# Gated cross-attention block on eight cores: transfers issued without a wait, row scores in pairs of 64 rows, a shorter gate chain, the second gate moved into the values

## The chip, the cores and the metric

The kernel runs on all 8 cores of one Trainium2 chip, each core with its own half of one batch entry and no exchange between cores. The metric is the device time in microseconds of the slowest core, lower is better. In the text, TensorE is the matmul engine, VectorE and ScalarE evaluate and copy, GpSimd is the fourth compute engine, and SyncE's queue issues most of the loads. Granted clock is what the profile lists as the share of TensorE's full clock.

## The reference

Two gated cross-attention layers, each followed by a gated feed-forward part; x is 4 x 512 x 128, the context 4 x 154 x 128. Cut to what matters:

```python
x = x + tanh(g_xattn[0]) * L0_xattn(layernorm(x), ctx, ctx, mask, Wq, Wk, Wv, Wu, bu)   # 16 heads of 8, masked softmax
x = x + tanh(g_ffn[0])   * L0_ffn(layernorm(x), Wg, W1, W2)                             # 8 experts, top 2
x = x + tanh(g_xattn[1]) * L1_xattn(layernorm(x), ctx, Wq, bq, Wk, bk, Wv, bv, Wr, br)
x = x + tanh(g_ffn[1])   * L1_ffn(layernorm(x), kernel, input_scale, kernel_scale, bias)

# L0_ffn: h = silu(x @ W1[e]);  y = h @ W2[e];  combine = top-2 softmax weights of x @ Wg;  out = sum_e combine_e * y_e
# L1_xattn: Q = x@Wq+bq; K = y@Wk+bk; V = y@Wv+bv; K_hat = cos(K@Wr+br); softmax(Q @ K_hat^T) @ V
# L1_ffn: round x and the kernel to float8_e4m3, multiply in float32, add the bias in bfloat16
```

## The kernel before

Each core has 256 tokens, as two tiles of 128 rows (s = 0 and 1). Everything stays on the core; there is one pass, with no loop over blocks that don't fit. Per tile the work runs through: layer norm, queries (four groups of four heads, `queries`), row scores and their maxima (`row_scores` on TensorE, `row_max` on VectorE), transposed scores, exponentials and weighted values (`scores`, `exponentials`, `weighted_v`), projection, layer norm, gate logits and top 2 (`gate_logits`, `top2`, `expert_weights`), eight experts (`up`, `silu`, `down`, `add_experts`), the second attention (`turn_x2`, `s1`, `second_probs`, `turn_p1`, `o1`), layer norm, rounding to 8 bits and the last product (`quantize`, `y1`).

What needs no tokens is worked out once: the keys of the first attention, spread into a block diagonal `kdiag` (`keys`, `key_rows`, `key_blocks`: head j of a group lies on rows 32j to 32j+31), the values (`values`), and for the second attention the features of the context (`context_features`, "kc"; then "z", "zred", "khat", "wqk") and its values `v1` (`second_values`, "v1").

The order of work is written out by hand: the table `ORDER` lists for each engine the steps in the order in which that engine issues them, as name:tile:part. Steps of different engines are tied by semaphores alone. An engine is in order, so a step that waits holds up every step behind it. Loads are issued by two queues: ScalarE's issues `ctx_wk` (context, constants, key weights) and `w_first` (identity, query and value weights); SyncE's issues x, the mask, and then, behind a wait for the landing of both, a 0.5 KB row with the bias of the second values, `w_ctx`, `w_rest`, the two expert weights (1 MB each) and the last kernel.

A row score in `row_scores` is four matmuls: for each half i of a group, 128 rows of `qst` against 308 columns of `kdiag`, and the mask bias through an identity. Each half has a PSUM bank of its own. VectorE takes the maxima of both halves at once, from one of two pairs of banks, so row score g waits for the maximum of g-2.

## Time and profile before

| | |
|---|---|
| median of 3 runs | 65.19 us (64.11 to 65.19) |
| profiled execution: its own time | 64.69 us |
| span of its slowest core (core 6) | 62.7 us |
| spans of all cores | 59.6 to 62.7 us |
| busy on core 6: TensorE, VectorE, ScalarE, GpSimd | 78%, 70%, 41%, 31% |
| chain of waits by engine: TensorE, VectorE, DMA | 52%, 21%, 13% |

The profiled execution's time is 2.0 us more than the span: that lies around the instructions. The chain of waits is followed back from the last instruction, and its shares say where the time of the span is set; a busy share alone does not. Matmuls in float32 are listed as two records each, those in 16 bits as one.

### The profile page before, as it was taken

What the parts mean: (1) busy time and instruction counts of PE and PEld (TensorE: products, weight loads), DVE (VectorE), ACT (ScalarE), POOL (GpSimd) and SP (SyncE); (2) the same over time, 40 slices, a digit from 0 to 9 for tenths busy, and PEclk for the clock granted to TensorE, in tenths of its full rate; (3) what the DMA queues carried; (4) which work ended last, traced back from release to release, by engine and by line L of the source; (5) the groups of instructions that cost most, each with busy time, mean ns of one, the idle gap of its engine ahead of it and who ended that gap; (6) DMA issues with size and microseconds to landing.
All of it is one profiled execution on the core that took longest, in us unless ns stands there. A gap on an engine that the chain in (4) does not pass through costs nothing.

```text
span 62.7 us, 1443 instructions; the slowest of 8 cores (59.6 to 62.7 us)
## 1 busy us (share of the span) xinstructions
PE 49.0 (78%) x538; PEld 36.9 (59%) x538; DVE 43.7 (70%) x137; ACT 25.8 (41%) x61; POOL 19.5 (31%) x47
## 2 busy tenths in 40 slices
PE   5999706979998999999989999999999634704200
PEld 1335506967664765766769979999998411501000
DVE  3652741597885899589368999888846897656970
ACT  0931150902948085755487407065693215000000
POOL 6944000680298984000300030007300060037300
PEclk9999999999999999999999999998888899555555
DMA  0781369899700000000000000000000000000011
GB/s 0 198 164 46 25 122 277 261 251 382 313 6 10 0 0 0 10 0 0 10 0 10 0 0 0 0 10 0 0 0 0 0 0 0 0 0 0 0 42 42
DMA packets 1592, 3.42 MB, mean 55 GB/s; under 512 B 177, under 2 KB 1330, under 8 KB 1330
## 3 DMA queue, kind: packets, MB, share of 16 engines
q1 hardware_dynamic: 1298, 2.99, 17.0%
q10 hardware_dynamic: 288, 0.35, 2.1%
q8 instruction: 4, 0.07, 0.4%
q14 instruction: 2, 0.02, 0.1%
HBM read 3.20 MB, written 0.13 MB: 53 GB/s over the span
## 4 chain that ended last, share of the span: by engine, by line
PE 52%; DVE 21%; DMA 13%; issue 4%; ACT 2%; POOL 2%; SPq 1%; DVEq 0%
PE ps L1003 10%; PE ps L939 8%; DMA mask_sb<-mask 7%; DMA ctxw_sb<-w_ctx 6%; PE ps L907 4%; PE ps L873 4%; PE ps L874 3%; PE ps L1031 3%; PE ps L912 3%; DVE kdiag L627 2%; PE ps L985 2%; PE ps L987 2%; PE ps L986 2%; POOL rstd L354 2%; DVE inv_sum L675 2%
## 5 line engine op out<-in xcount | busy, mean ns | idle before, releaser
L354 POOL TENSOR_TENSOR rstd<-var_e,half_neg 128x1 f32<-128x1 f32 (+1 forms) x7 | 4.1, 582 | 27.8 <-DVE var_e L593 27.8
L1003 PE MATMUL ps<-w_sb,h_sb 128*128 128x128 f32 x64 | 8.9, 296 | 0.0
L1003 PEld LDWEIGHTS ps<-w_sb,h_sb 128*128 128x128 f32 x64 | 8.1, 204 | 0.2
L519 ACT ACTIVATE probs<-ps 128x512 f32<-128x512 f32 x10 | 5.7, 597 | 6.0 <-PE ps L912 4.6
L656 DVE TENSOR_REDUCE neg_max<-ps 128x4 f16<-128x616 f32 x8 | 6.3, 804 | 1.7 <-PE ps L874 1.7
L544 ACT ACTIVATE h_sb<-ps 128x512 f32<-128x512 f32 x8 | 4.7, 597 | 5.9 <-PE ps L987 5.9
L725 DVE SCALAR_TENSOR_TENSOR acc<-ps,wx,acc 128x128 f32<-128x128 f32 x14 | 4.9, 349 | 1.9 <-PE ps L1003 1.5
L1052 PE MATMUL ps<-const-float32-0.0 128*128 128x512 bf16 x14 | 5.4, 567 | 0.8 <-PEq L1128 0.8
L987 PE MATMUL ps<-xn_hi,w_lo 128*128 128x128 f16 x32 | 5.9, 224 | 0.0
L985 PE MATMUL ps<-xn_hi,w_hi 128*128 128x128 f16 x32 | 5.9, 224 | 0.0
L986 PE MATMUL ps<-xn_lo,w_hi 128*128 128x128 f16 x32 | 5.9, 224 | 0.0
L873 PE MATMUL ps<-kdiag,qst 128*128 128x308 f16 x16 | 4.4, 293 | 0.5 <-DVE kdiag L627 0.4
L874 PE MATMUL ps<-bias_st,identb 128*128 128x308 bf16 x16 | 4.4, 293 | 0.0
L1052 PEld LDWEIGHTS ps<-const-float32-0.0 128*128 128x128 bf16 x14 | 1.8, 134 | 3.9 <-issue 3.7
L494 ACT ACTIVATE w_hi<-w_sb 128x512 f16<-128x512 f32 x4 | 2.4, 625 | 2.7 <-DMA w_sb<-w 2.7
L939 PE MATMUL ps<-probs,v_col 128*32 128x128 f32 x64 | 3.3, 282 | 0.0
L650 DVE SCALAR_TENSOR_TENSOR qst<-q_hi,ctx_wk_sb,ps 128x256 f16<-128x256 f16 (+1 forms) x3 | 1.7, 569 | 2.3 <-ACT q_hi L504 2.3
L1037 PE MATMUL ps<-identb,xb 128*128 128x128 bf16 x2 | 0.5, 260 | 3.5 <-DVE xb L597 3.5
L986 PEld LDWEIGHTS ps<-xn_lo,w_hi 128*128 128x128 f16 x32 | 3.2, 100 | 0.1
L985 PEld LDWEIGHTS ps<-xn_hi,w_hi 128*128 128x128 f16 x32 | 3.2, 100 | 0.0
L987 PEld LDWEIGHTS ps<-xn_hi,w_lo 128*128 128x128 f16 x32 | 3.2, 100 | 0.0
L939 PE MATMUL ps<-probs,one_col 128*32 128x128 f32 x64 | 3.2, 273 | 0.0
(179 smaller groups left out, 117.0 us busy)
## 6 DMA issues: line engine op xcount, KB each, us to landing
w_sb<-w SPq DMA_DIRECT2D x2, 1024.0 KB, 9.1
rest_sb<-w_rest SPq DMA_DIRECT2D x1, 199.5 KB, 4.5
ctxw_sb<-w_ctx SPq DMA_DIRECT2D x1, 193.0 KB, 3.6
first_sb<-w_first ACTq DMA_DIRECT2D x1, 192.0 KB, 4.8
mask_sb<-mask SPq DMA_DIRECT2D x1, 154.0 KB, 4.6
ctx_wk_sb<-ctx_wk ACTq DMA_DIRECT2D x1, 148.5 KB, 3.1
x_sb<-x SPq DMA_DIRECT2D x1, 128.0 KB, 2.9
out<-x SPq DMA_DIRECT2D x2, 64.0 KB, 1.5
```

Source lines behind the costliest of these rows:

```text
L354: nc.gpsimd.tensor_tensor(rstd[:, n, t], var_e[:, n, t], half_neg[:, t], ALU.pow).then_inc(rstd_ready[s], 1)
L519: nc.scalar.activation(probs[:, s, u, :], bank(SCB + n % 2), ACT.Exp).then_inc(probs_ready, 1)
L656: nc.vector.tensor_reduce(neg_max[:, s, g, :].rearrange("p (j r) -> p j r", r=ROWS)[:, :, MROW], quarters(ROWB + 2 * (g % 2)), X, ALU.max, ...
L725: nc.vector.scalar_tensor_tensor(out=acc[:, s, e % 2, :], in0=ps[:, DOWNB[v % 2], D * (e % 2):D * (e % 2) + D], scalar=wx[:, s, e:e + 1], ...
L873: nc.tensor.matmul(o, qst[:, s, g, :], kdiag[:, g, 2 * i:2 * i + 2, :], start=True, stop=False)
L874: last = nc.tensor.matmul(o, identb[:, :], bias_st[:, s, :].unsqueeze(1).broadcast_to([P, 2, T]), start=False, stop=True)
L939: last = nc.tensor.matmul(o[r, P * part:P * part + P], v, probs[:, s, u, P * j:P * j + P], start=(u == 0 and part == 0), stop=(u == NG and ...
L985: nc.tensor.matmul(o, w1_hi[:, f, :], xn_hi[:, s, :], start=True, stop=False)
L986: nc.tensor.matmul(o, w1_hi[:, f, :], xn_lo[:, s, :], start=False, stop=False)
L987: last = nc.tensor.matmul(o, w1_lo[:, f, :], xn_hi[:, s, :], start=False, stop=True)
L1003: last = nc.tensor.matmul(ps[:, DOWNB[v % 2], D * (e % 2):D * (e % 2) + D], h_sb[:, s, 2 * e + c, :], w2_sb[:, 2 * e + c, :], start=(c == ...
L1052: nc.tensor.matmul(bank(idle), zero.broadcast_to([P, P]), zero.broadcast_to([P, 4 * P]), start=True, stop=True)
```

## The change

- SyncE no longer waits for x and the mask before it issues the other loads. The row with the bias `bv1` and its load are gone; `bv1` is now replicated to 128 rows in `w_rest`, which grows by 64 KB.
- `row_scores`: the two matmuls with `kdiag` take only the 64 rows on which their half of the block diagonal is not zero (rows 0 to 63, rows 64 to 127). They are issued one behind the other, then the two bias matmuls.
- `second_values`: the two matmuls that added `bv1` are gone. The step has semaphores of its own, and stands behind the first attention. ScalarE copies the values times the gate, and GpSimd adds the gated bias (`value_bias`). `inverse_sums` no longer multiplies by the gate. `turn_x2` waits for the copy, `o1` for the sum.
- `expert_weights`: one instruction makes both weights, one compares both indices, one multiplies; the cast of the indices is gone.
- `over` on GpSimd is made with a second multiplication by 1.
- `ORDER`: steps are listed in another order on all four engines. On TensorE "kc" moves from ahead of the queries to behind the first row score, and "v1" and "wqk" stand directly behind the turn of the first tile's normalized rows; on ScalarE "w_up" (high parts of the expert weights) moves behind the first exponentials, and "khat" ahead of "xn1_t"; on VectorE the low parts "w_lo" move back by one to a few steps and "w_fp8" moves ahead to the first tile's projection.

```diff
             sp.dma_start(mask_sb[:, :, :].rearrange("p s t -> p (s t)"), mask[:, :]).then_inc(mask_in, 16)
-            sp.wait_ge(x_in, 16)
-            sp.wait_ge(mask_in, 16)
-            sp.dma_start(rows_sb[:, :], w_rows[:, :]).then_inc(rows_in, 16)
             sp.dma_start(ctxw_sb[:, :], w_ctx[:, :]).then_inc(ctxw_in, 16)
...
+
+            def value_bias(*_):
+                pool.wait_ge(gates_set, 1)
+                settled(nc.gpsimd.tensor_scalar(g_bv[:, :], w_r("bv1"), gates[:, 2:3], None, ALU.mult))
+                pool.wait_ge(v1_copied, 1)
+                nc.gpsimd.tensor_tensor(v1[0:TH, :, :], v1[0:TH, :, :],
+                                        g_bv[0:TH, :].unsqueeze(1).broadcast_to([TH, 2, D]), ALU.add
+                                        ).then_inc(v1_ready, 1)
...
+            def second_values(*_):
+                act.wait_ge(v1_mm, 1)
+                act.wait_ge(gates_set, 1)
             nc.scalar.activation(v1[0:TH, :, :],
-                                     ps[0:TH, VB, 2 * P:2 * P + 2 * D].rearrange("p (c d) -> p c d", d=D), ACT.Copy
-                                     ).then_inc(v_ready, 1)
+                                     ps[0:TH, VB, 2 * P:2 * P + 2 * D].rearrange("p (c d) -> p c d", d=D), ACT.Copy,
+                                     scale=gates[0:TH, 2:3]).then_inc(v1_copied, 1)
...
             def expert_weights(s, _):
 
-                settled(nc.vector.max_index(top_i[:, s, :], top8[:, s, :], logits[:, s, :]))
-                settled(nc.vector.tensor_copy(top_f[:, s, :], top_i[:, s, 0:2]))
+                nc.vector.max_index(top_i[:, s, :], top8[:, s, :], logits[:, s, :])
                 dve.wait_ge(th_ready[s], 1)
                 dve.wait_ge(gates_set, 2)
-                nc.vector.tensor_scalar(gw[:, s, 0:1], th[:, s:s + 1], 1.0, half_gate[:, 0:1], ALU.add, ALU.mult)
-                settled(nc.vector.tensor_scalar(gw[:, s, 1:2], th[:, s:s + 1], 1.0, half_gate[:, 1:2],
-                                                ALU.subtract, ALU.mult))
-                for k in range(2):
-                    last = nc.vector.tensor_scalar(pick[:, s, k, :], cst("iota"), top_f[:, s, k:k + 1],
-                                                   gw[:, s, k:k + 1], ALU.is_equal, ALU.mult)
-                settled(last)
-                settled(nc.vector.tensor_tensor(wx[:, s, :], pick[:, s, 0, :], pick[:, s, 1, :], ALU.add))
+                settled(nc.vector.scalar_tensor_tensor(out=gw[:, s, :], in0=half_gate[:, 2:4], scalar=th[:, s:s + 1],
+                                                       in1=half_gate[:, 0:2], op0=ALU.mult, op1=ALU.add))
+                settled(nc.vector.tensor_tensor(pick[:, s, :, :], cst("iota").unsqueeze(1).broadcast_to([P, 2, E_N]),
+                                                top_i[:, s, 0:2].unsqueeze(2).broadcast_to([P, 2, E_N]), ALU.is_equal))
+                settled(nc.vector.tensor_tensor(picked[:, s, :, :], pick[:, s, :, :],
+                                                gw[:, s, :].unsqueeze(2).broadcast_to([P, 2, E_N]), ALU.mult))
+                settled(nc.vector.tensor_tensor(wx[:, s, :], picked[:, s, 0, :], picked[:, s, 1, :], ALU.add))
...
-                settled(nc.vector.tensor_scalar(r1g[:, s:s + 1], r1[:, s:s + 1], gates[:, 2:3], None, ALU.mult))
...
             def second_values(*_):
                 pe.wait_ge(ctxw_in, 16)
-                pe.wait_ge(rows_in, 16)
-                pe.wait_ge(ones_set, 1)
+                pe.wait_ge(probs_ready, UNITS * ST)
                 for c in range(2):
-                    o = ps[0:TH, VB, 2 * P + D * c:2 * P + D * c + D]
-                    nc.tensor.matmul(o, ones_row[:, 0:TH], row("bv1"), start=True, stop=False)
-                    last = nc.tensor.matmul(o, ctx_sb[:, TH * c:TH * c + TH], w_c("wv1"), start=False, stop=True)
-                last.then_inc(v_mm, 1)
+                    last = nc.tensor.matmul(ps[0:TH, VB, 2 * P + D * c:2 * P + D * c + D],
+                                            ctx_sb[:, TH * c:TH * c + TH], w_c("wv1"), start=True, stop=True)
+                last.then_inc(v1_mm, 1)
...
+                half = P // 2
+                o = quarters(ROWB + 2 * (g % 2))
                 for i in range(2):
-                    o = quarters(ROWB + 2 * (g % 2))[:, 2 * i:2 * i + 2, :]
-                    nc.tensor.matmul(o, qst[:, s, g, :], kdiag[:, g, 2 * i:2 * i + 2, :], start=True, stop=False)
-                    last = nc.tensor.matmul(o, identb[:, :], bias_st[:, s, :].unsqueeze(1).broadcast_to([P, 2, T]),
+                    r = slice(half * i, half * i + half)
+                    nc.tensor.matmul(o[:, 2 * i:2 * i + 2, :], qst[r, s, g, :], kdiag[r, g, 2 * i:2 * i + 2, :],
+                                     start=True, stop=False)
+                for i in range(2):
+                    last = nc.tensor.matmul(o[:, 2 * i:2 * i + 2, :], identb[:, :],
+                                            bias_st[:, s, :].unsqueeze(1).broadcast_to([P, 2, T]),
                                             start=False, stop=True)
                 last.then_inc(row_mm[s], 1)
...
 "tensor":
-                warm:7:14 kx xn0_t kc q xn0_t:1 q:0:1 vx q:1 row z row:0:1 cen v1 max row:0:2 row:0:3 sc sc:0:1
+                warm:7:14 kx xn0_t vx xn0_t:1 q q:0:1 q:1 row kc row:0:1 z row:0:2 cen max row:0:3 sc sc:0:1
```

At the front TensorE stands as follows before: keys, turned rows of tile 0, "kc" (L842), then the queries (L835) and values (L809, L812), and the first row scores.

```order
L801 MATMUL ps<-ctx_wk_sb,wk_x 128x154 x4
L828 MATMUL ps<-first_sb,xn 128x128
L842 MATMUL ps<-ctx_wk_sb,ctxw_sb 128x154
L835 MATMUL ps<-xn_t,wq_x 128x128 x2
L828 MATMUL ps<-first_sb,xn 128x128
L835 MATMUL ps<-xn_t,wq_x 128x128 x2
L809 MATMUL ps<-first_sb,ctx_wk_sb 128x128
L812 MATMUL ps<-first_sb,ctx_rest 128x32 x4
L835 MATMUL ps<-xn_t,wq_x 128x128 x4
L873 MATMUL ps<-kdiag,qst 128x2x154
```

In the changed kernel:

```order
L802 MATMUL ps<-ctx_wk_sb,wk_x 128x154 x4
L828 MATMUL ps<-first_sb,xn 128x128
L810 MATMUL ps<-first_sb,ctx_wk_sb 128x128
L813 MATMUL ps<-first_sb,ctx_rest 128x32 x4
L828 MATMUL ps<-first_sb,xn 128x128
L835 MATMUL ps<-xn_t,wq_x 128x128 x8
L875 MATMUL ps<-kdiag,qst 128x2x154 x2
L878 MATMUL ps<-bias_st,identb 128x2x154 x2
```

The context features (L842) are no longer ahead of the queries, and the values are. The 64-row pair (L875) precedes the two bias matmuls (L878).

At the end of the first attention TensorE has before: the last weighted values of tile 1 (L939), with the turn of tile 0's normalized rows (L962) inside, then the gate logits.

```order
L939 MATMUL ps<-probs,v_col 32x128 x4
L939 MATMUL ps<-probs,one_col 32x128 x4
L962 MATMUL ps<-first_sb,xn 128x128
L939 MATMUL ps<-probs,vrest_col 32x128 x4
L939 MATMUL ps<-probs,onerest_col 32x128 x4
L968 MATMUL ps<-wg_hi,xn_hi 128x8
L969 MATMUL ps<-wg_lo,xn_hi 128x8
L970 MATMUL ps<-wg_hi,xn_lo 128x8
```

In the changed kernel:

```order
L944 MATMUL ps<-probs,v_col 32x128 x4
L944 MATMUL ps<-probs,one_col 32x128 x4
L944 MATMUL ps<-probs,vrest_col 32x128 x4
L944 MATMUL ps<-probs,onerest_col 32x128 x4
L967 MATMUL ps<-first_sb,xn 128x128
L821 MATMUL ps<-ctxw_sb,ctx_wk_sb 77x128 x2
L960 MATMUL ps<-khat,wq_c 128x154
L961 MATMUL ps<-khat,rest_sb 128x154
L990 MATMUL ps<-xn_hi,w_hi 128x128
```

The turn (L967) stands behind all weighted values (L944), and the second values (L821) and "wqk" (L960, L961) stand between it and the first expert matmul (L990).

ScalarE at the same place, before: the last exponentials, the copy of the turned rows (`xn_hi`), the table load and the cosine (`khat`).

```order
L519 ACTIVATE probs<-ps 128x512 x7
L534 ACTIVATE xn_hi<-ps 128x128
L523 ACT_TABLE_LOAD
L523 ACTIVATE scratch<-gates 128x1
L525 ACTIVATE khat<-z_in 128x154
```

In the changed kernel:

```order
L523 ACTIVATE probs<-ps 128x512 x2
L527 ACT_TABLE_LOAD
L527 ACTIVATE scratch<-gates 128x1
L529 ACTIVATE khat<-z_in 128x154
L538 ACTIVATE xn_hi<-ps 128x128
```

The table load and the cosine have moved ahead of the copy.

## Rows read from the trace of the kernel before

**Rows 1.** Timeline of core 6 to the first row scores: start us, us, engine, line, operation [idle before].
```profile
5.82 0.32 DVE L633 TENSOR_SCALAR kept<-mask_sb 128x308 bf16<-128x308 int32 x1 [1.11 <-DMA mask_sb<-mask]
6.01 1.21 PE L801 MATMUL ps<-ctx_wk_sb,wk_x 128*128 128x154 f32 x8
6.95 0.60 DVE L597 TENSOR_SCALAR xn<-x_sb,mv,rstd_q 128x128 f32<-128x128 f32 x2
...
8.75 0.86 DVE L612 SCALAR_TENSOR_TENSOR k_st<-k_hi,ctx_wk_sb,ps 128x616 f16<-128x616 f16 x1 [1.20 <-ACT k_hi L443]
9.89 0.53 PE L842 MATMUL ps<-ctx_wk_sb,ctxw_sb 128*128 128x154 f32 x2 [2.15 <-DMA ctxw_sb<-w_ctx]
...
11.48 0.98 PE L812 MATMUL ps<-first_sb,ctx_rest 128*128 128x32 f32 x8
...
12.00 1.53 DVE L627 COPY kdiag<-k_st 32x616 f16<-32x616 f16 x4
...
12.30 1.14 PE L835 MATMUL ps<-xn_t,wq_x 128*128 128x128 f32 x8
...
13.79 0.29 PE L873 MATMUL ps<-kdiag,qst 128*128 128x308 f16 x1 [0.36 <-DVE kdiag L627]
```

**Rows 2.** Timeline of core 7: its mask, and its first row score.
```profile
4.68 0.31 DVE L633 TENSOR_SCALAR kept<-mask_sb 128x308 bf16<-128x308 int32 x1
...
11.78 0.29 PE L873 MATMUL ps<-kdiag,qst 128*128 128x308 f16 x1 [0.22 <-DVE kdiag L627]
```

**Rows 3.** The page: DMA rates in 40 slices, and two transfers, KB, us to landing.
```profile
GB/s 0 198 164 46 25 122 277 261 251 382 313 6 10 0 0 0 10 0 0 10 0 10 0 0 0 0 10 0 0 0 0 0 0 0 0 0 0 0 42 42
...
rest_sb<-w_rest SPq DMA_DIRECT2D x1, 199.5 KB, 4.5
...
kern_all<-kern SPq DMA_DIRECT2D x1, 64.0 KB, 9.7
```

**Rows 4.** Timeline of core 6, TensorE: the second values, up to the first turned maxima.
```profile
15.41 0.44 PE L821 MATMUL ps<-rows_sb,ones_row 1*77 1x128 f32 x2
...
16.80 0.28 PE L889 MATMUL ps<-ident,neg_max 128*128 128x128 f16 x2
```

**Rows 5.** Chain of waits, a matmul of a row score: start us, us that count.
```profile
14.21 0.13 PE ps L873
```

**Rows 6.** Timeline of core 6, TensorE: rest scores, then plain scores.
```profile
24.39 0.39 PE L907 MATMUL ps<-identb,bias_rest 128*128 128x512 bf16 x1
24.70 0.41 PE L916 MATMUL ps<-qst,kdiag 128*26 128x128 f16 x16
25.04 0.39 PE L907 MATMUL ps<-identb,bias_st 128*128 128x512 bf16 x1
25.27 0.39 PE L912 MATMUL ps<-qst,kdiag 128*128 128x128 f16 x4
```

**Rows 7.** Timeline of core 6, VectorE: two row maxima, and the reciprocal of the sums.
```profile
14.51 1.59 DVE L656 TENSOR_REDUCE neg_max<-ps 128x4 f16<-128x616 f32 x2 [0.47 <-PE ps L874]
...
26.85 0.96 DVE L675 RECIPROCAL inv_sum<-ps 128x128 f32<-128x128 f32 x1 [0.15 <-PE ps L939]
```

**Rows 8.** Timeline of core 6, TensorE: the last weighted values of the first attention.
```profile
31.73 0.40 PE L939 MATMUL ps<-probs,onerest_col 128*32 128x128 f32 x8
```

**Rows 9.** Busy time in one stretch: PE, PEld, DVE, ACT, POOL (instructions), granted clock, DMA.
```profile
38.00:48.40 10.40, 10.40 (x115) 10.25 (x112) 8.21 (x35) 5.79 (x14) 1.82 (x4) 0.89 0.01 2
```

**Rows 10.** Timeline of core 6, ScalarE: the function table before the cosine.
```profile
31.89 1.28 ACT L523 ACT_TABLE_LOAD   x1
```

**Rows 11.** Timeline of core 6, VectorE: the second gate in the tail.
```profile
54.10 0.21 DVE L755 TENSOR_SCALAR r1g<-r,gates 128x1 f32<-128x1 f32 x1
54.72 0.35 DVE L759 SCALAR_TENSOR_TENSOR x<-ps,r1g,acc 128x128 f32<-128x128 f32 x1 [0.40 <-PE ps L1031]
```

**Rows 12.** Spans and granted clocks of two cores.
```profile
core 0: 61.3 us, clock 0.932
core 6: 62.7 us, clock 0.901
```

More of the change, by code:

```diff
@@ L51, with flamingo_half @@
 CTX_COLS, CTX_N = columns([("wk1", P), ("wr1", P), ("wv1", P), ("bk1", 1), ("br1", 1)])
-REST_COLS, REST_N = columns([("wu0", P), ("bu0", P), ("wq1", P), ("bq1", 1), ("wg", E_N), ("g", 4), ("s", 2)])
-ROW_COLS, ROW_N = columns([("bv1", P)])
+REST_COLS, REST_N = columns([("wu0", P), ("bu0", P), ("wq1", P), ("bq1", 1), ("wg", E_N), ("g", 4), ("s", 2), ("bv1", P)])
 CONST_COLS, CONST_N = columns([("iota", E_N), ("one", 1), ("k_part", 1), ("q_part", 1), ("own_group", NG)])
-def flamingo_half(nc, x, ctx_wk, mask, w_first, w_ctx, w_rest, w_rows, w1, w2, kern, out):
+def flamingo_half(nc, x, ctx_wk, mask, w_first, w_ctx, w_rest, w1, w2, kern, out):
     D = P
@@ L294, in flamingo_half @@
             "scalar": listed("""
-                wk wq xn0_t kx xn0_t:1 q kc idents q:0:1 w_up q:1 z gates cen vhi sc sc:0:1 w_up:0:1 sc:0:2
-                w_up:0:2 w_up:0:3 sc:0:3 sc:0:4 sc:1 sc:1:1 sc:1:2 sc:1:3 sc:1:4 xn1_t khat gate up up:0:1 up:0:2
-                xn1_t:1 up:0:3 up:1 gate:1 x2_t wqk up:1:1 up:1:2 up:1:3 s1 p1_t x2_t:1 s1:1 p1_t:1
+                wk wq kx xn0_t idents xn0_t:1 vhi q q:0:1 gates kc q:1 z cen sc w_up sc:0:1 w_up:0:1 sc:0:2
+                sc:0:3 sc:0:4 w_up:0:2 sc:1 sc:1:1 sc:1:2 w_up:0:3 sc:1:3 sc:1:4 khat xn1_t up up:0:1 v1 gate
+                up:0:2 xn1_t:1 up:0:3 gate:1 up:1 wqk up:1:1 x2_t up:1:2 up:1:3 s1 p1_t x2_t:1 s1:1 p1_t:1
                 """),
             "gpsimd": listed("""
-                early sums norm0 w_gate bias centre x_bu bias:1 zred bias_r norm1 norm1:1 norm2 w_fp8 norm2:1
-                norm3 norm3:1 xq xq:1
+                sums early norm0 bias centre x_bu bias:1 w_gate bias_r zred norm1 norm1:1 norm2 v1 w_fp8 norm2:1
+                norm3 xq norm3:1 xq:1
                 """),
@@ L566, in _ @@
             nc.scalar.activation(scratch[:, :], half_neg[:, 0:1], ACT.Exp)
-            run("scalar", {"wk": key_weights, "wq": query_weights0, "kx": keys, "idents": identities, "xn0_t": copy_xn0, "q": queries, "vhi": values,
+            run("scalar", {"wk": key_weights, "wq": query_weights0, "kx": keys, "idents": identities, "xn0_t": copy_xn0, "q": queries, "vhi": values, "v1": second_values,
                  "cen": centred_weights,
@@ L1092 @@
         "wr1": a["L1_xattn_Wr"], "bq1": a["L1_xattn_bq"].reshape(P, 1), "bk1": a["L1_xattn_bk"].reshape(P, 1),
-        "br1": a["L1_xattn_br"].reshape(P, 1), "bv1": a["L1_xattn_bv"].reshape(1, P),
+        "br1": a["L1_xattn_br"].reshape(P, 1), "bv1": rows(a["L1_xattn_bv"]),
     }
```

62 lines of the change are left out of this document (30 added, 32 removed).

## The prediction

> **What bounds the kernel now.** I read the chain of waits first, then the timeline of the slowest core (core 6) engine by engine, then the same places on the other cores. Until 13.79 us no row score runs, and the reader is to see in [rows 1] why. The mask has landed by 5.82; VectorE makes the normalized rows by 7.55; TensorE has multiplied the keys by 7.22. Then TensorE stands still for 2.15 us, because the step "kc" (L842) is next in its order and waits for `w_ctx`, which SyncE issued only when the mask had landed. The queries, the values and tile 1's queries all lie behind it, and the first row score comes at 13.79, just behind the last block of `kdiag` [rows 1]. A core whose mask came at 4.68 had its first row score at 11.78 [rows 2].
>
> From there to the last weighted values, which end at 31.73 + 0.40 = 32.13 [rows 8], TensorE is the engine on the chain nearly throughout, with VectorE's row maxima (0.8 us each, eight of them, [rows 7]) close beside it. From 32.13 to the end of the experts' last `down` at about 48.4 TensorE is full: in the last 10.40 us of that it is busy 10.40 us [rows 9]. The tail, 14.3 us, is one chain from engine to engine with short instructions.
>
> **Front.** The change takes away the wait ahead of `w_ctx`, and moves "kc" behind the first row score. Either edit alone would take the 2.15 us away. What is late next is found by walking two engines forward from 7.22. TensorE: turn of tile 0 from 7.3 to 7.5, values about 1.05 us to 8.6 (0.98 for L812 and the start of L809 ahead of it), second turn 0.15, then the queries, 16 records in place of the 8 that take 1.14 [rows 1], so 2.25 us: 11.0. VectorE: the copy `k_hi` ends at about 8.0, since ScalarE now makes it first, `k_st` takes 0.86 and the four copies to `kdiag` 1.53 [rows 1], and the first `qst`, half a microsecond, now stands behind them: 11.0 again. The two paths meet, so row scores could start at 11.1. Core 7, whose mask was early, started at 11.78 waiting for `kdiag` [rows 2]. That is the bound on the other side, and I take a value near it, 11.6, since half a microsecond of delay on the mask is likely once 2.5 MB follow it into the same queue. **Front: 13.79 to 11.6, -2.2 us** (bounds -2.7 and -1.7). Cores with an early mask gain 0.2 to 0.9 only, but they are not the slowest.
>
> The other waits at the front are covered: `gates` on ScalarE now waits for `w_rest` at about 10.5. That load took 4.5 us from issue [rows 3], is issued 4.5 us earlier and grows by a third, so it should land at 7 to 8. Were it later than 10.5, "kc", "q:1" and "z" behind it on ScalarE would wait. The expert weights' first copy moves off the path of "q:1" and "z" as well.
>
> **Middle**, 13.79 to 32.13, 18.34 us. What leaves TensorE: the second values, 16.80 - 15.41 = 1.39 us [rows 4]. What comes: "kc", two records, 0.37 us from its start to that of the next, a part of the 0.53 in [rows 1]. The turn of the normalized rows leaves this stretch (0.3 us). VectorE's order puts two low-part steps and the scales ahead of the shift "max:1:1" and one low-part step ahead of the reciprocal of 0.96 us [rows 7], so the projection in TensorE's order waits for it, for about 0.5 us by the walk.
>
> Then the row scores. A matmul with 308 columns counts 0.13 us [rows 5]. If the two 64-row matmuls run side by side, eight row scores save 8 x 0.13 = 1.05 us. But TensorE goes from 128 rows to 64 and back once per row score. What a change of the array's division costs shows in [rows 6]: the bias matmul takes 0.31 us when 26-column matmuls follow (24.39 to 24.70) and 0.23 us when 128-column ones do (25.04 to 25.27), so 0.08 per change; the 16 small ones, at a quarter of 16 x 0.055 = 0.22, take 0.34 with the change behind them, so 0.12. Those are column divisions, and no row shows one by rows. With two such changes per row score it is 8 x (0.2 - 0.13) = +0.5 us, without any -1.05. I take the middle, -0.4, as parts of the changes may hide. **Middle: -1.4 + 0.4 - 0.3 + 0.5 - 0.4 = -1.2 us** (bounds -1.85 and -0.3).
>
> The Trainium skill, in TensorEngine Tiling (Array Packing), section Tiling Modes, says that changing the tiling mode drains TensorE, and that different tiles can run in parallel. By the first sentence the row scores would gain nothing, by the second they would save a quarter. [rows 6] agree with a drain for columns.
>
> **Late**, 32.13 to 48.4. TensorE is full here, so what is added counts whole: two matmuls of the second values, 1.39 / 4 = 0.35 us each, and the turn, 0.3, less about 0.25 us that it stood still before the gate logits. The cosine now runs ahead of the copy of the turned rows on ScalarE, with its table load of 1.28 us [rows 10]; the last exponential ends well over a microsecond ahead of the last weighted values in the new order, and the second values and "wqk" fill TensorE meanwhile, so I cost it at nothing; without that cover it would be about 1 us. The shorter gate chain saves VectorE two instructions and a settling wait per tile, but the end of this stretch is set by TensorE's work, so it brings nothing; it is cover for `down:0:1`, which must wait for the gap of the gate logits. The low part "w_lo:0:3" costs 0.7 us on VectorE, ahead of tile 1's projection, which delays tile 1's normalized rows; TensorE has `up:0:2`, `down` and `down:0:1` to do by then. **Late: +0.8 us** (+0.5 to +1.2).
>
> **Tail.** The product with the gate, 0.21 us, goes away, but VectorE sat idle for 0.40 us right behind it [rows 11]: nothing. The reciprocal of tile 0 now stands behind the last `down` additions, where VectorE is on the chain: +0.2. GpSimd's added bias for `o1` (about 1.4 us) comes right behind the second layer norm's deviation, some 5 us before `o1` needs it: nothing. **Tail: +0.2.**
>
> **Sum:** -2.2 - 1.2 + 0.8 + 0.2 = -2.4 us. The profiled execution took 64.69 us with a span of 62.7, so 2.0 us around it that stay: 64.69 - 2.4 = **62.3 us**, span 60.3. That execution lies between the lowest (64.11) and the median (65.19) of the runs. Core 6 is at a lower granted clock than core 0 (0.901 and 0.932) and 1.4 us longer [rows 12], with nearly the same front, so by the sum a core like core 0 would end at 58.9.
>
> **Rivals.**
>
> *Everything pays.* The mask is not delayed and the 64-row pairs run side by side with no cost for the changes. Front -2.7, middle -1.85, late and tail +1.0 less a little: -3.6, **61.1 us**. For it: the two walks meet at 11.0 without slack used. Against it: [rows 6]. Chance 0.14.
>
> *Taken back in the middle.* The front gains 1.7, but the changes of division cost their full 0.2 per row score, and row maxima and waits of the shifts set the pace (eight maxima are 6.4 us and can't shrink), so the middle gains 0.3 or nothing: -0.5 to -1.0, **63.9 us**. For it: in the middle three engines are close, and what TensorE saves may turn into waits for maxima. Against it: 1.39 us of matmuls certainly leave. Chance 0.19.
>
> *The early loads are late (slower).* x, context, the first weights and the mask move in the first 4.7 us at 164 to 198 GB/s, while the later, larger ones reached 382 [rows 3]; now 2.5 MB more are in flight behind them on every core at once. Each microsecond by which the mask comes after 5.8 moves the first row score by one, because the normalized rows wait for it. The sum of the other terms is -0.2, and the front's is -2.7 plus the delay. So from 2.9 us of delay on, a mask at 8.7, the kernel is slower, and at about 4.2 us by over 2%. If the queues gave each transfer an even share at some 260 GB/s, 3.2 MB would take 12 us and the mask would come at some 10: **66.0 us**. Against it: the last kernel is 64 KB, was issued last and took 9.7 us to land [rows 3], behind both expert weights, so one queue serves its transfers in turn, and the mask is ahead of the large ones. Chance 0.09.
>
> The Trainium skill, in DMA: Bandwidth & Descriptors, section Queues, rings and completion order, says that the two issuing queues share the same 16 engines in turn, and that a semaphore's increment lands only behind every earlier write of its engine. By that rule `w_first`, on ScalarE's queue, shares its last 38 KB with `w_ctx`, which is 0.2 us on a load with a microsecond of slack; no row of this trace shows the mask beside a large load.
>
> **How the numbers follow.** Forecast 0.58 at 62.3 (its own bounds 61.3 to 63.6), the first rival 0.14, the second 0.19, the third 0.09. The range 61.0 to 64.4 takes in the forecast's bounds and most of both neighbours, and leaves out the slow end. About 2% is what a measurement of this kernel can tell from no change, so faster means under 63.4: the first two cases except a sliver, 0.70; within 2%: 0.21; slower: 0.09.
>
> **What would show it.** TensorE's idle time before L842 gone; `w_ctx` landed by 7.5; kept at 5.8 to 6.5; first row score at 11.1 to 11.8 on core 6. Row scores: starts of the two 64-row matmuls less than 0.05 us apart if they run side by side, and gaps before the bias matmul if the change costs. First attention over at about 28.8. TensorE full from there for 17 us, with the second values inside. The prediction is wrong if the mask lands after 8, if VectorE's maxima show gaps that TensorE's waits for ScalarE explain, or if the copy of the turned rows ends more than 1.5 us after the last weighted values.

## The result, and the profile after

| | before | changed |
|---|---|---|
| median (lowest to highest) | 65.19 us (64.11 to 65.83) | 60.83 us (60.65 to 60.89) |
| ratio, with 95% interval | | 0.942 (0.932 to 0.951) |
| profiled execution, span | 64.69, 62.7 us (core 6) | 60.89, 58.9 us (core 7) |

The change is worth 3.8 us in the profiled executions, and 5.8% by the ratio, where 2.4 us were forecast. The median lies 0.2 us under the range's lower end; the ratio times 65.19 is 61.4. I cut both timelines of TensorE at four points: the first row score, the end of the first attention's last weighted values, the first turn of the second probabilities (tile 0's), and the last instruction. In the profiled execution of before, cores 4 to 7 had a lower granted clock than cores 0 to 3 (medians 0.903 and 0.931), so rows of a core 0 stand beside those of the slowest cores.

| us | front | middle | late | tail |
|---|---|---|---|---|
| before, core 6 | 13.79 | 18.34 | 16.09 | 14.48 |
| before, core 0 | 13.57 | 18.52 | 15.32 | 13.89 |
| changed, core 7 | 11.62 | 16.84 | 15.94 | 14.50 |
| changed, core 0 | 10.57 | 16.84 | 15.93 | 13.66 |
| forecast of the difference | -2.2 | -1.2 | +0.8 | +0.2 |
| core 6 to core 7 | -2.2 | -1.5 | -0.15 | 0.0 |

The middle and the late stretch take 16.84 and 15.93 us on all eight cores, to 0.02 us. The late stretch of before took 15.31 us on six cores. On core 6 it took 16.09, with the granted clock of 0.89 that [rows 9] list for its last 10 us; the changed kernel's core 7 has 1.00 there (columns as in [rows 9]):

```profile
28.46:44.40 15.94, 15.48 (x182) 15.03 (x183) 12.16 (x48) 8.94 (x22) 3.46 (x7) 1.00 0.01 3
```

So the late stretch is really 0.62 us longer, and 0.78 of the 3.8 us is a granted clock that the slowest core of the one profile had and that of the other had not. The forecast took the clock of core 6 to stay.

**Front.** Timeline of core 7, the slowest, to set beside [rows 1, 2]:

```profile
4.57 0.32 DVE L637 TENSOR_SCALAR kept<-mask_sb 128x308 bf16<-128x308 int32 x1
...
6.69 1.21 PE L802 MATMUL ps<-ctx_wk_sb,wk_x 128*128 128x154 f32 x8
...
9.09 2.02 PE L835 MATMUL ps<-xn_t,wq_x 128*128 128x128 f32 x16
...
9.70 1.34 DVE L631 COPY kdiag<-k_st 32x616 f16<-32x616 f16 x4
...
11.08 0.87 DVE L654 SCALAR_TENSOR_TENSOR qst<-q_hi,ctx_wk_sb,ps 128x256 f16<-128x256 f16 x2
...
11.62 0.30 PE L875 MATMUL ps<-kdiag,qst 64*128 64x308 f16 x2 [0.50 <-DVE qst L654]
```

TensorE goes from keys to queries without standing, and VectorE's `qst` is the last thing that the row score waits for. That is the walk of the forecast. Here the start is set by the end of the keys (7.90); on core 4 it is set by the mask, behind which SyncE's next loads now follow without a wait:

```profile
6.94 0.32 DVE L637 TENSOR_SCALAR kept<-mask_sb 128x308 bf16<-128x308 int32 x1 [2.20 <-DMA mask_sb<-mask]
...
8.61 0.30 PE L828 MATMUL ps<-first_sb,xn 128*128 128x128 f32 x1 [1.62 <-DVE xn L601]
...
11.85 0.30 PE L875 MATMUL ps<-kdiag,qst 64*128 64x308 f16 x2
```

On all eight cores the first row score comes at the later of two times: 3.7 us after the end of the keys (cores 0, 3, 5, 6, 7), or 4.9 us after the mask is in use (cores 1, 2, 4). The mask was used at 4.5 to 6.9 us over the cores, against 4.5 to 6.0 before. The page's DMA rows, to set beside [rows 3] (KB, us to landing):

```profile
rest_sb<-w_rest SPq DMA_DIRECT2D x1, 263.5 KB, 5.7
...
mask_sb<-mask SPq DMA_DIRECT2D x1, 154.0 KB, 3.3
```

`w_rest` takes 1.2 us longer than before, with a third more to move, and "gates" on ScalarE still has it in time.

**Middle.** Timeline of core 7, TensorE: one row score, with the turned maxima ahead of it and a plain score's bias behind.

```profile
14.28 0.28 PE L894 MATMUL ps<-ident,neg_max 128*128 128x128 f16 x2
14.49 0.30 PE L875 MATMUL ps<-kdiag,qst 64*128 64x308 f16 x2
14.73 0.43 PE L878 MATMUL ps<-bias_st,identb 128*128 128x308 bf16 x2
15.00 0.38 PE L912 MATMUL ps<-identb,bias_st 128*128 128x512 bf16 x1
```

The 64-row matmuls do run side by side: the row of both (x2) is 0.30 us long, as one alone is (0.29), where the two bias matmuls, one behind the other, have 0.43. But from the pair's start to the next it is 0.24, not 0.13, and the two turned maxima ahead, which take 0.11 when no change follows (third experiment), now take 0.21. So a row score pays about 0.1 on the way into the 64-row division and 0.1 on the way out, and saves 0.13.

The Trainium skill, TensorEngine Tiling (Array Packing), section Key Properties, says that changing the mode drains TensorE and that different tiles may run in parallel. The trace agrees with both sentences: 0.1 us at each change, and the pair in the time of one.

**Late.** TensorE, and ScalarE's table load, cosine and copy, at the end of the first attention on core 7. These answer to [rows 4, 8, 10].

```profile
28.07 0.39 PE L944 MATMUL ps<-probs,onerest_col 128*32 128x128 f32 x8
28.58 0.33 PE L967 MATMUL ps<-first_sb,xn 128*128 128x128 f32 x1
28.75 0.60 PE L821 MATMUL ps<-ctxw_sb,ctx_wk_sb 128*77 128x128 f32 x4
29.18 0.51 PE L960 MATMUL ps<-khat,wq_c 128*128 128x154 f32 x2
```

```profile
27.38 1.28 ACT L527 ACT_TABLE_LOAD   x1
...
28.79 0.32 ACT L529 ACTIVATE khat<-z_in 128x154 f32<-128x154 f32 x1
29.01 0.26 ACT L538 ACTIVATE xn_hi<-ps 128x128 f16<-128x128 f32 x1
```

The second values take 0.43 us, not 0.70. Before, the four matmuls used 1 row and 128 rows of the array in turn, at 0.35 each; the two that are left have one shape and take 0.22 each. The cosine and its table load fit in front of the copy, as forecast: the copy ends 0.8 us after the last weighted values.

### The profile page after: what moved, and what is told of

Its sections match the earlier page's. It is cut to its first block, busy times and chain, and to the rows that moved or that the text cites. A ratio compares the mean times of both kernels' runs of the same rounds, so it can differ in the third digit from the quotient of the medians.

```text
span 58.9 us, 1434 instructions; the slowest of 8 cores (57.0 to 58.9 us)
## 1 busy us (share of the span) xinstructions
PE 47.1 (80%) x534; PEld 34.8 (59%) x534; DVE 41.9 (71%) x131; ACT 26.4 (45%) x61; POOL 19.6 (33%) x48
## 3 DMA queue, kind: packets, MB, share of 16 engines
q1 hardware_dynamic: 1296, 3.05, 18.5%
## 4 chain that ended last, share of the span: by engine, by line
PE 57%; DVE 26%; ACT 7%; issue 4%; POOL 1%; DVEq 0%; ACTq 0%
PE ps L1008 13%; PE ps L1058 10%; PE ps L878 5%; DVE w_lo L623 3%; PE ps L875 3%; DVE inv_sum L679 3%; PE ps L990 3%; PE ps L991 3%; PE ps L992 3%; ACT L527 2%; DVE kdiag L631 2%; PE ps L1037 2%; ACT probs L523 2%; PE ps L944 2%; PE ps L917 2%
## 5 line engine op out<-in xcount | busy, mean ns | idle before, releaser
L1058 PE MATMUL ps<-const-float32-0.0 128*128 128x512 bf16 x14 | 6.1, 625 | 0.8 <-PEq L1133 0.8
L990 PE MATMUL ps<-xn_hi,w_hi 128*128 128x128 f16 x32 | 5.8, 219 | 0.0
L878 PE MATMUL ps<-bias_st,identb 128*128 128x308 bf16 x16 | 3.5, 298 | 0.0
L944 PE MATMUL ps<-probs,v_col 128*32 128x128 f32 x64 | 3.2, 277 | 0.0
L944 PE MATMUL ps<-probs,one_col 128*32 128x128 f32 x64 | 3.2, 272 | 0.0
L990 PEld LDWEIGHTS ps<-xn_hi,w_hi 128*128 128x128 f16 x32 | 3.1, 98 | 0.0
L917 PE MATMUL ps<-qst,kdiag 128*128 128x128 f16 x32 | 3.1, 219 | 0.0
L912 PE MATMUL ps<-identb,bias_st 128*128 128x512 bf16 x8 | 3.1, 382 | 0.0
L917 PEld LDWEIGHTS ps<-qst,kdiag 128*128 128x128 f16 x32 | 2.5, 98 | 1.0
## 6 DMA issues: line engine op xcount, KB each, us to landing
ctx_wk_sb<-ctx_wk ACTq DMA_DIRECT2D x1, 148.5 KB, 3.0
```

Source lines behind the costliest of these rows:

```text
L878: last = nc.tensor.matmul(o[:, 2 * i:2 * i + 2, :], identb[:, :], bias_st[:, s, :].unsqueeze(1).broadcast_to([P, 2, T]), start=False, stop ...
L917: last = nc.tensor.matmul(o[:, P * j:P * j + P], kdiag[:, u, j, 0:T0], qst[:, s, u, :], start=False, stop=(j == HG - 1), skip_group_check= ...
L944: last = nc.tensor.matmul(o[r, P * part:P * part + P], v, probs[:, s, u, P * j:P * j + P], start=(u == 0 and part == 0), stop=(u == NG and ...
L990: nc.tensor.matmul(o, w1_hi[:, f, :], xn_hi[:, s, :], start=True, stop=False)
L1058: nc.tensor.matmul(bank(idle), zero.broadcast_to([P, P]), zero.broadcast_to([P, 4 * P]), start=True, stop=True)
```

## The experiments

The first four ran on one chip, with the kernel before at 64.21 us median. The next four ran on another (65.19), and the last four on a third (65.34). Stages are in the order front (slowest core), middle, late.

**1. The changed kernel again** (no edit).

> The changed kernel again, as the control on this chip. Every theory expects 60.7 to 60.9 us and the same stages on its fast cores: 16.84 us from the first row score to the last weighted values, 15.9 us from there to the first turned second probabilities.

60.75 us, ratio 0.945 (0.935 to 0.955). Middle 16.84, late 15.92 on every core; the latest first row score at 11.95, the mask in use by 7.04. The stages repeat, the fronts of the cores don't.

**2. SyncE's wait put back.**

```diff
             sp.dma_start(mask_sb[:, :, :].rearrange("p s t -> p (s t)"), mask[:, :]).then_inc(mask_in, 16)
+            sp.wait_ge(x_in, 16)
+            sp.wait_ge(mask_in, 16)
             sp.dma_start(ctxw_sb[:, :], w_ctx[:, :]).then_inc(ctxw_in, 16)
```

> The changed kernel with SyncE's wait for x and the mask put back ahead of the large loads. Theory 1 (moving the context features made the front; the lift adds a little): the mask is back at 6.0 or earlier on every core instead of up to 6.9, but the gates on ScalarE wait for w_rest until about 11.2 instead of 10.5, and the context features, tile 1's queries and the cosine arguments behind them come later: 61.2 us, 0.4 slower. Theory 2 (the mask is what sets the slowest core's front): the first row score comes 0.5 us earlier on the slowest core, 60.3 us. Theory 3 (the lift made the front): the 2 us return, 63 us.

59.87 us (59.50 to 60.91), ratio 0.931 (0.918 to 0.943). The mask is in use by 5.69 on all cores and row scores start at 10.18 to 11.16, against 10.53 to 11.85. Timeline of core 2, where `w_rest` came latest:

```profile
5.59 0.32 DVE L639 TENSOR_SCALAR kept<-mask_sb 128x308 bf16<-128x308 int32 x1 [0.87 <-DMA mask_sb<-mask]
...
10.48 0.30 PE L877 MATMUL ps<-kdiag,qst 64*128 64x308 f16 x2
10.99 0.42 PE L844 MATMUL ps<-ctx_wk_sb,ctxw_sb 128*128 128x154 f32 x2
11.24 0.20 ACT L487 ACTIVATE gates<-rest_sb 128x4 f32<-128x4 f32 x1 [1.16 <-DMA rest_sb<-w_rest]
```

With "kc" behind the row score the wait costs TensorE nothing ahead of it; the 1.16 us of ScalarE became 0.14 us of the middle (16.98). So no gain of lifting the wait is left once the order is the new one. The slowest start came 0.7 us later without the wait, but not all of that is the mask: the keys ended by 7.46 here and by 7.90 in the changed kernel's profile, and 3.7 us behind 7.90 is 11.6 with or without the wait. By the medians it is 0.9 us, but the intervals of the ratios overlap. It has the lowest median of all versions.

**3. Row scores with 128 rows**, bias behind each, in the changed kernel.

```diff
-                half = P // 2
-                o = quarters(ROWB + 2 * (g % 2))
                 for i in range(2):
-                    r = slice(half * i, half * i + half)
-                    nc.tensor.matmul(o[:, 2 * i:2 * i + 2, :], qst[r, s, g, :], kdiag[r, g, 2 * i:2 * i + 2, :],
...
+                    o = quarters(ROWB + 2 * (g % 2))[:, 2 * i:2 * i + 2, :]
+                    nc.tensor.matmul(o, qst[:, s, g, :], kdiag[:, g, 2 * i:2 * i + 2, :], start=True, stop=False)
...
```

> The changed kernel with the row scores as before: 128 rows, each half's bias matmul behind it. Theory 1 (each change of the array's division costs 0.1 us, and TensorE's work sets the middle): a row score takes 0.52 us again instead of 0.61, the middle shrinks by up to 0.7 us, 60.2 us. Theory 2 (the row maxima and their waits set the middle): no change, 60.8. Theory 3 (as the prediction took it, pairs pay 0.4 us in all): 61.2.

60.53 us (60.37 to 61.53), no interval; middle 16.51 on all cores, late 15.92. The medians can't tell so little, the stage can: the row pairs cost 0.33 us, together with the order of the bias matmuls, which this edit puts back too. The same place on core 7's TensorE:

```profile
13.96 0.27 PE L889 MATMUL ps<-ident,neg_max 128*128 128x128 f16 x2
14.07 0.29 PE L873 MATMUL ps<-kdiag,qst 128*128 128x308 f16 x1
...
14.61 0.39 PE L907 MATMUL ps<-identb,bias_st 128*128 128x512 bf16 x1
```

From the turned maxima to the plain score's bias it is 0.65 us here (13.96 to 14.61) and 0.72 with pairs (14.28 to 15.00). Eight times 0.07 would be 0.56; the stage shows 0.33, so not every row score pays in full.

**4. The old gate chain** in the changed kernel (`expert_weights` and `half_gate` of before).

```diff
-                nc.vector.max_index(top_i[:, s, :], top8[:, s, :], logits[:, s, :])
+                settled(nc.vector.max_index(top_i[:, s, :], top8[:, s, :], logits[:, s, :]))
+                settled(nc.vector.tensor_copy(top_f[:, s, :], top_i[:, s, 0:2]))
...
```

> The changed kernel with the old gate chain (a cast, two weights apart, two picks). Theory 1 (TensorE is full in the late stretch and the chain is beside it): 0 to +0.1 us, 60.9. Theory 2 (the chain is on the path through the first additions and the second down): about 0.4 us per tile, the first at least in full, 61.2 to 61.6.

61.01 us, ratio 0.948 (0.936 to 0.961). Late 16.26 us on all cores, 0.34 more; middle unchanged. Core 7's VectorE in this kernel, from the copy of the logits to the weights and tile 1's normalized rows:

```profile
31.02 0.16 DVE L705 COPY logits<-ps 128x8 f32<-128x8 f32 x1
...
32.85 0.17 DVE L723 TENSOR_TENSOR wx<-pick 128x8 f32<-128x8 f32 x1
33.05 0.35 DVE L602 TENSOR_SCALAR xn<-x,mv,rstd 128x128 f32<-128x128 f32 x1
```

and in the changed kernel:

```profile
32.43 0.16 DVE L704 COPY logits<-ps 128x8 f32<-128x8 f32 x1
...
33.94 0.17 DVE L720 TENSOR_TENSOR wx<-picked 128x8 f32<-128x8 f32 x1
34.14 0.35 DVE L601 TENSOR_SCALAR xn<-x,mv,rstd 128x128 f32<-128x128 f32 x1
```

2.03 us against 1.71 until the normalized rows. They are turned by TensorE 6.40 us after the weighted values, not 6.10, and all behind them is later by that.

**5. The kernel before with SyncE's wait taken away.**

```diff
-            sp.wait_ge(x_in, 16)
-            sp.wait_ge(mask_in, 16)
             sp.dma_start(rows_sb[:, :], w_rows[:, :]).then_inc(rows_in, 16)
```

> The kernel before, with SyncE's wait for x and the mask gone and nothing else. Theory 1 (either the lift or the move of the context features takes the front's wait away, but the lift delays the mask on the slowest cores): w_ctx lands by about 7, the idle time ahead of L842 is gone, the mask lands up to 7.0 on some cores, first row score there at 12.5 to 13 instead of 13.4 to 14.2; the first expert weights land earlier, so the middle is at most 18.3 on all cores. Total -1.2 to -1.8 us. Theory 2 (the lift is worth nothing or harms): same or slower than before.

61.86 us, ratio 0.957 (0.947 to 0.967). Core 6, TensorE:

```profile
7.84 0.30 PE L826 MATMUL ps<-first_sb,xn 128*128 128x128 f32 x1
7.97 0.43 PE L840 MATMUL ps<-ctx_wk_sb,ctxw_sb 128*128 128x154 f32 x2
...
12.10 0.29 PE L871 MATMUL ps<-kdiag,qst 128*128 128x308 f16 x1 [0.26 <-DVE kdiag L625]
```

The 2.15 us are gone, row scores start at 11.35 to 12.11, and the middle shrinks too, from 18.34 to 19.76 down to 18.02 on all cores, as ScalarE's "w_up" waits 0.30 to 1.59 us for the first expert weights in place of 2.72 to 4.02, and starts at 11.2 to 12.4 in place of 13.4 to 15.6. This one edit of two lines is the larger part of the whole gain.

**6. The kernel before with "kc" moved behind the first row score**, on TensorE and ScalarE, loads held back.

```diff
 "tensor":
-                warm:7:14 kx xn0_t kc q xn0_t:1 q:0:1 vx q:1 row z row:0:1 ...
+                warm:7:14 kx xn0_t q xn0_t:1 q:0:1 vx q:1 row kc row:0:1 z ...
 "scalar":
-                wk wq xn0_t kx xn0_t:1 q kc idents q:0:1 w_up q:1 z ...
+                wk wq xn0_t kx xn0_t:1 q idents q:0:1 kc w_up q:1 z ...
```

> The kernel before, with the context features (L842 on TensorE, kz on ScalarE) moved behind the first row score and nothing else; the loads are still held back. Theory 1 (ScalarE waits next, at the high part of the expert weights that land at 15.2, with tile 1's queries and the cosine arguments behind it): the first row score comes at 11.5 on the slow cores, but the middle grows to 20 us or more, and the total gains 0.5 us or less. Theory 2 (nothing is late next): -2 us.

65.54 us, ratio 1.010 (0.995 to 1.025): no gain shown. Timelines of core 6, TensorE and GpSimd:

```profile
13.87 0.42 PE L873 MATMUL ps<-kdiag,qst 128*128 128x308 f16 x1 [2.66 <-POOL bias_st L387]
...
11.72 0.24 POOL L427 TENSOR_SCALAR wg_s<-rest_sb 128x8 f32<-128x8 f32 x1 [6.13 <-DMA rest_sb<-w_rest]
...
12.92 0.85 POOL L387 TENSOR_SCALAR bias_st<-kept,fill 128x154 bf16<-128x154 bf16 x1
```

GpSimd's step "w_gate" waits for `w_rest` ahead of the mask bias. TensorE's wait for `w_ctx` has turned into one, 2.66 us long, for that bias. On core 5, where the bias came in time, ScalarE was next:

```profile
15.58 0.63 ACT L494 ACTIVATE w_hi<-w_sb 128x512 f16<-128x512 f32 x1 [2.51 <-DMA w_sb<-w]
...
17.12 0.27 PE L889 MATMUL ps<-ident,neg_max 128*128 128x128 f16 x2 [1.76 <-ACT z_k L513]
```

**7. The same, with "w_up" behind the first exponentials.**

```diff
 "scalar":
-                ... q idents q:0:1 kc w_up q:1 z gates cen vhi sc sc:0:1 w_up:0:1 ...
+                ... q idents q:0:1 kc q:1 z gates cen vhi sc w_up sc:0:1 w_up:0:1 ...
```

> As the run with the context features moved, and the first high part of the expert weights on ScalarE moved behind the first exponentials as well; loads still held back. Theory 1: this frees tile 1's queries from the load, the middle is 18.4 us on every core, the first row score at 11.5: -2.2 us on the slowest core. Theory 2 (ScalarE's wait was covered): no better than with the context features moved alone.

65.94 us (64.16 to 66.78), no interval, so the 2.2 us that the first theory expected are not there. The middle is 18.57 on seven cores, so ScalarE's wait is gone. Core 6 still stood 2.27 us for the mask bias, until 13.46, and then its granted clock fell. Windows of core 6: busy PE, PEld, DVE, ACT, POOL, then granted clock:

```profile
12.00:14.00 2.00, 0.54 (x5) 0.47 (x6) 0.00 (x0) 0.00 (x0) 1.68 (x4) 1.00 0.96 262
14.00:16.00 2.00, 2.00 (x12) 1.51 (x10) 1.81 (x3) 1.01 (x3) 0.00 (x0) 0.69 0.99 402
16.00:18.00 2.00, 2.00 (x8) 0.99 (x6) 0.45 (x1) 0.80 (x5) 1.46 (x3) 0.50 0.32 118
18.00:20.00 2.00, 2.00 (x10) 1.40 (x10) 0.29 (x1) 0.71 (x3) 1.83 (x4) 0.50 0.00 0
```

0.50 is the lower level, 1.2 GHz. This core's middle took 21.62 us, 3.05 more than on its neighbours, behind 2.27 us in which TensorE stood. That the standing brought the fall is not shown: core 2 of the kernel before stood 2.34 us ahead of "kc" and was granted 1.00 behind it.

**8. A low part back ahead of tile 0's projection** in the changed kernel: "w_lo:0:3" ahead of "proj", "w_fp8" behind `down:0:1`, as before.

```diff
 "vector":
-                w_fp8 proj norm1 xn1 xn1_t attn:1 w_lo:0:3 proj:1 norm1:1 gate pick xn1:1 down xn1_t:1 down:0:1
-                down:0:2 gate:1 ...
+                w_lo:0:3 proj norm1 xn1 xn1_t attn:1 proj:1 norm1:1 gate pick xn1:1 down xn1_t:1 down:0:1
+                w_fp8 down:0:2 gate:1 ...
```

> The changed kernel with VectorE's last low part back ahead of tile 0's projection, and the rounding of the last kernel back behind the second expert additions, as before the change. Theory 1 (the low part of 0.7 us between tile 1's normalization and its projection lies on the path to the gate logits, as the gate chain does): the late stretch shrinks from 15.92 by 0.3 to 0.6 us. Theory 2 (TensorE is full there): 15.9, no change. The rounding, 1.45 us of VectorE among the additions, may hold up the additions: then 16 or more.

61.63 us, ratio 0.951 (0.936 to 0.966). Late 16.70 us, 0.78 more. On core 7 TensorE waits ahead of a `down` for `h_sb`, which ScalarE makes behind `th` of tile 1's gates, and `th` waits for VectorE's `gap`:

```profile
38.18 0.20 ACT L543 ACTIVATE th<-gap 128x1 f32<-128x1 f32 x1 [2.50 <-DVE gap L706]
...
38.92 1.16 PE L1008 MATMUL ps<-w_sb,h_sb 128*128 128x128 f32 x8 [0.56 <-ACT h_sb L548]
```

and the same wait in the changed kernel:

```profile
37.77 0.20 ACT L543 ACTIVATE th<-gap 128x1 f32<-128x1 f32 x1 [1.59 <-DVE gap L706]
```

The five rounding steps of "w_fp8" (35.57 to 36.94 on VectorE) now stand between the experts' additions and ahead of `gap`, and ScalarE and TensorE wait behind it. The edit moves two steps, and how much each costs was not run apart.

**9. Edits 2 and 3 together.**

```diff
+            sp.wait_ge(x_in, 16)
+            sp.wait_ge(mask_in, 16)
             sp.dma_start(ctxw_sb[:, :], w_ctx[:, :]).then_inc(ctxw_in, 16)
...
-                half = P // 2
-                o = quarters(ROWB + 2 * (g % 2))
                 for i in range(2):
...
+                    o = quarters(ROWB + 2 * (g % 2))[:, 2 * i:2 * i + 2, :]
...
```

> The changed kernel with both of its two losing parts undone: SyncE's wait for x and the mask is back, and the row scores take 128 rows with the bias behind each half. Theory 1 (the two are independent: 0.3 us in the middle by the stage times, and the mask no later than 6.0): middle 16.51 on every core, first row score at 11.2 or earlier, 59.5 us, under the changed kernel's 60.8 by 1.2. Theory 2 (the row maxima take the slack back once the front is earlier): 59.9, as with the wait alone.

60.57 us (60.55 to 60.99), ratio 0.945 (0.937 to 0.952). Middle 16.51 on seven cores and mask in use by 5.95, so both edits act. On core 1 the middle took 17.13: ScalarE waited 1.69 us there for `w_rest`, and TensorE 0.63 us for what ScalarE makes behind it, so holding the loads back can still cost a core 0.6 us. The total is 1.1 us above the expected 59.5. The slowest cores (3, 5 and 7, spans 58.4 to 58.5) start row scores at 11.5 because their keys end at 7.76 to 7.84, against 6.37 on core 2, which had its row score at 10.47. The part that varies is when TensorE has the keys done (last section). Whether this version beats the second experiment, on another chip, stays open.

**10. The kernel before, loads held back, with three steps moved:** "kc", "w_up", and GpSimd's "w_gate" behind both mask biases.

```diff
 "gpsimd":
-                early sums norm0 w_gate bias centre x_bu bias:1 zred ...
+                early sums norm0 bias centre x_bu bias:1 w_gate zred ...
```

> The kernel before with its loads held back, and three steps moved: the context features behind the first row score, the first high part of the expert weights behind the first exponentials, and on GpSimd the gate weights (which wait for w_rest) behind both mask biases. Theory 1 (what was late next behind the context features was the mask bias, queued behind the gate weights): first row score at 11.2 to 11.8 on all cores, middle 18.6, no core with a stall at the front, 61.5 to 62 us. Theory 2 (the held-back loads themselves are the limit): 64 to 65 us, as without the third move.

62.03 us, ratio 0.967 (0.957 to 0.976). Row scores from 10.77 to 11.66, middle 18.56. Three moved steps do what lifting the wait does in two lines (61.86). The waits of experiment 6 were the causes.

**11. The low part ahead of "w_fp8" and "proj"** in the changed kernel (one run).

```diff
-                w_fp8 proj norm1 xn1 xn1_t attn:1 w_lo:0:3 proj:1 ...
+                w_lo:0:3 w_fp8 proj norm1 xn1 xn1_t attn:1 proj:1 ...
```

> The changed kernel with VectorE's last low part ahead of the rounding and tile 0's projection, so that only it leaves the place between tile 1's normalization and projection. Theory 1 (that place is on the path): late stretch 15.2 to 15.6 us instead of 15.92, middle at most 0.3 longer. Theory 2 (only the rounding's place mattered in the earlier run): late 15.9. A single look, read by stage times, which repeat within 0.02 us.

62.45 us; middle 16.84, late 17.16, so 1.24 more, which neither theory had. The low part now delays tile 0's projection, and TensorE of core 7 waits for the normalized rows:

```profile
28.68 0.33 PE L967 MATMUL ps<-first_sb,xn 128*128 128x128 f32 x1 [1.39 <-DVE xn L601]
```

**12. The second gate back in `inverse_sums`,** in the changed kernel (one run). `v1` and `bv1` are copied ungated.

```diff
+                settled(nc.vector.tensor_scalar(r1g[:, s:s + 1], r1[:, s:s + 1], gates[:, 2:3], None, ALU.mult))
...
-                                     scale=gates[0:TH, 2:3]).then_inc(v1_copied, 1)
+                                     ).then_inc(v1_copied, 1)
...
-                                                       scalar=r1[:, s:s + 1], in1=acc[:, s, 1, :],
+                                                       scalar=r1g[:, s:s + 1], in1=acc[:, s, 1, :],
```

> The changed kernel with the second gate multiplied into the inverse sums again, as before the change, instead of into the values (the values are copied without it). Theory 1 (as predicted: beside the path): tails of 13.7 to 14.5 us, as in the changed kernel. Theory 2 (in the new order the product stands between the last additions and the second layer norm of tile 1, on VectorE's chain): tails longer by 0.2 us at equal clock.

60.89 us; middle and late unchanged. From the start of the last row of expert additions to tile 1's last normalized rows it is 7.84 us on core 5 and 7.37 in the changed kernel. Core 5's VectorE, this kernel and then the changed one:

```profile
49.39 0.15 DVE L757 RECIPROCAL r<-sum 128x1 f32<-128x1 f32 x1
49.58 0.21 DVE L758 TENSOR_SCALAR r1g<-r,gates 128x1 f32<-128x1 f32 x1
49.83 0.35 DVE L762 SCALAR_TENSOR_TENSOR x<-ps,r1g,acc 128x128 f32<-128x128 f32 x1
```

```profile
49.26 0.16 DVE L756 RECIPROCAL r<-sum 128x1 f32<-128x1 f32 x1
49.48 0.35 DVE L760 SCALAR_TENSOR_TENSOR x<-ps,r,acc 128x128 f32<-128x128 f32 x1
```

On this core `x` waits for nothing else, so both products (0.25 us of VectorE's queue each) count, 0.47. On core 7, at a mean granted clock of 0.90, `x` waits 0.78 us for TensorE anyway, and only the product of tile 0 counts, 0.24.

## Why the prediction was right in its direction and wrong in its size

**Front, right, in part by luck.** -2.2 forecast and -2.2 measured, with the mechanism named: two walks that meet. The walk gave 11.0 from keys that end at 7.22, so 3.8 us, and 3.7 was measured. TensorE stood 0.5 us for `qst` on four cores (0, 3, 5, 7) and hardly at all on the other four, and row scores start at 10.53 to 11.85. The half microsecond on top was put down to the mask. On core 7 the mask was early, and the start is late because the keys ended at 7.90, 0.68 us later than in the forecast (the early clock, last section); on core 4 the mask came 1.1 us later, not 0.5. That both end near 11.6 is luck. The mask's delay (6.9 at most here, 7.3 in experiment 11, where 8.7 would have made the kernel slower) is too small for the third rival, which fell.

**Front, wrong sentence.** "Either edit alone would take the 2.15 us away." Lifting the wait does (experiment 5); moving "kc" does not (experiment 6). I walked TensorE and VectorE forward from 7.22 and left out GpSimd and ScalarE, whose next steps waited for `w_rest` and the expert weights. For the sum it made no difference, as both edits were there.

**Middle, mis-sized by 0.3.** -1.2 forecast, -1.5 on core 6 to core 7. Two terms of it were off in opposite directions. The row pairs, taken at -0.4, cost +0.33 (experiment 3); the truth lay nearer to the bound of full drains, +0.5, than to that of none, -1.05, and [rows 6] had given the drain at 0.08 to 0.12, which is what rows cost too. So the rest of the stage gained 1.8 where I had counted 0.8. The runs give part of it: lifting the wait alone takes core 6's middle from 18.34 to 18.02 (experiment 5), and the projection waited 0.23 us for `att_t`, not 0.5. "kc" seems fairly sized: with it and "w_up" moved, the middle is 18.56 against 18.02 (experiments 10 and 5), 0.54 for the 0.4. About 0.6 us is left. The weighted values stand in joined groups in the changed kernel, with fewer changes of columns between them; that would fit, but it was not run by itself.

**Late, mis-sized by 0.2, and a clock.** +0.8 forecast, +0.62 at equal clock. The second values cost 0.43 rather than 0.70. "The end of this stretch is set by TensorE's work, so it brings nothing" was the step that failed: the shorter gate chain is worth 0.34 us (experiment 4), and VectorE's steps put elsewhere cost 0.78 (experiment 8, two steps) or 1.24 (experiment 11). The path that experiment 8 shows runs from VectorE's additions and `gap` over ScalarE's `th` and `h_sb` to TensorE's `down`; in the changed kernel too ScalarE waits 1.59 us for `gap`. [rows 9] says that TensorE was busy 10.40 of 10.40 us, and I read that as full. But the experts' first matmuls there are listed with 0.22 to 0.24 us each while the next starts 0.056 to 0.066 us later, so a short idle time disappears under the records' ends. The terms don't close: second values 0.43, turn 0.3, idle time -0.25 and gate chain -0.34 make +0.14, and of the other 0.5 us the timeline shows one part, 0.31 us in which tile 1's projection waits for `att_t` (30.93 on core 7), a wait that the forecast does not have. The rest was not traced.

**Tail, wrong in sign.** +0.2 forecast; at equal clock (cores 0) -0.2. "VectorE sat idle for 0.40 us right behind it: nothing" read [rows 11] of the slowest core only. Experiment 12 gives 0.24 us on such a core and 0.47 on core 5, and core 0 of before has no idle time behind the product (53.12 + 0.21, then `x` at 53.37). The +0.2 for the reciprocal was not run by itself; -0.47 and +0.2 together would be close to the -0.2 measured.

**The rest.** 0.78 us of the profiled difference is core 6's granted clock, as shown above. Against the median, 62.3 was 1.5 us too high. The first rival's time (61.1) came nearest, but not by its mechanism, as the 64-row pairs lost time. The 38 KB beside the Trainium skill's rule on the two queues set `w_first` (192 KB) against the mask (154 KB) alone; the page's loads of both queues up to there, 148.5 + 192 and 128 + 154, differ by 58.5 KB. The sum didn't use it.

## What to carry to other kernels

When a wait on the path is taken away, walk every engine's queue forward from that point, also those that had been idle: each may hold a step that waits for the same late load. A busy share of 100% in a stretch of short, overlapping matmuls does not show that TensorE sets the pace; a delay put into another engine's queue there does. Whether a load is to be held back is decided again once the order has changed: here lifting the wait was worth 3 us before the steps were moved, and no run shows a gain from it after.
